# Moving the four low-rank preparation steps behind six layer steps in a single-core transformer block

### What is the reference?

```
h = x + attention(chain1(x, style))        # alibi, causal softmax, output product
c = chain2(h, style)                       # layers 1 to 4 on groups of 4 batches
A_g = sum_n gate[g, n] * lora_A[n]         # per group of 4 batches, also B_g
y = h + c @ ffn_kernel + bias + (c @ A_g.T) @ B_g.T + (c @ A_s.T) @ B_s.T
```

### Which lines change?

LORA.0, which stood between PV.7 and OUT.7, LORA.1, which stood between L4.2 and L4.3, and LORA.2 and LORA.3, which stood before L1.4, now stand together behind L3.4. L2.4, L2.5, L1.6 and L3.4, which stood behind Y.1, now stand before the block, and AX.0, Y.0, AX.2 and Y.1 directly behind it. All steps keep their instructions. Since every engine follows the list, the copies of the low-rank factors and the split of the feed-forward weights (which VectorE does in LORA.1) move with it, as do the bank assignments.

```diff
-        order += of(0, "PV.7") + of(1, "LORA.0") + of(0, "OUT.7")
-
-        order += of(1, "L4.2 LORA.1 L4.3 LORA.2 LORA.3 L1.4 AX.0 Y.0 AX.2 Y.1 L2.4 L2.5 L1.6 L3.4 L2.6 Y.2 L2.7 "
+        order += of(0, "PV.7 OUT.7")
+
+        order += of(1, "L4.2 L4.3 L1.4 L2.4 L2.5 L1.6 L3.4 LORA.0 LORA.1 LORA.2 LORA.3 AX.0 Y.0 AX.2 Y.1 L2.6 Y.2 L2.7 "
                        "L4.4 L4.5 Y.3 AX.4 L3.6 Y.4 L4.6 L4.7 Y.5 AX.6 Y.6 Y.7")
```

### Where does the old version spend its time?

One profiled execution on the slowest core, in us unless ns is written; L12 is line 12 of the kernel. 1 busy time (PEld: TensorE's weight loads), 2 busy tenths in 40 slices (PEclk: granted clock), 3 DMA queues, 4 the chain that ended last, 5 costly groups with the idle time before them and its releaser, 6 DMA issues.

```text
span 378.6 us, 6181 instructions
## 1 busy us (share of the span) xinstructions
PE 346.8 (92%) x2400; PEld 225.7 (60%) x2400; DVE 294.9 (78%) x504; ACT 141.3 (37%) x322; POOL 133.7 (35%) x153
## 2 busy tenths in 40 slices
PE   4999879999999999998697698999989999999996
PEld 3234629873696748967496235338479854375673
DVE  4778997168786999599999999999997735567461
ACT  1337570156953018300103025877440063550500
POOL 5322672808019630478005607232364000033000
PEclk9879998999999999999899699999999999999999
DMA  7838210000000001000300001028110011000001
GB/s 223 336 108 301 89 45 13 0 2 0 2 2 0 30 0 58 2 2 2 104 28 2 1 28 57 0 64 321 70 57 29 2 56 57 1 28 29 28 29 55
DMA packets 15581, 21.39 MB, mean 56 GB/s; under 512 B 2112, under 2 KB 10304, under 8 KB 15040
## 3 DMA queue, kind: packets, MB, share of 16 engines
q1 hardware_dynamic: 15264, 17.39, 13.7%
q10 hardware_dynamic: 288, 3.61, 2.4%
HBM read 16.79 MB, written 4.19 MB: 55 GB/s over the span
## 4 chain that ended last, share of the span: by engine, by line
PE 54%; DVE 31%; ACT 5%; DMA 4%; issue 3%; POOL 1%; SPq 1%; POOLq 0%; ACTq 0%; DVEq 0%
PE acc L576 18%; PE acc L541 6%; PE acc L495 6%; DVE pblk L1133 5%; PE acc L557 3%; PE acc L476 3%; DMA lbT<-in_lora_bT 3%; PE acc L479 2%; ACT z1b L710 2%; DVE S L1120 2%; PE acc L608 2%; PE acc L659 2%; PE acc L509 2%; DVE taps L968 2%; PE acc L635 2%
## 5 line engine op out<-in xcount | busy, mean ns | idle before, releaser
L816 POOL TENSOR_TENSOR km<-kT,const 128x1024 f32<-128x1024 f32 x32 | 63.0, 1970 | 77.3 <-DVE kT L1092 59.4
L710 ACT ACTIVATE z<-acc,tabB,tabA 128x128 f32<-128x128 f32 x176 | 64.8, 459 | 45.0 <-PE acc L495 23.1
L1133 DVE STREAM_TRANSPOSE pblk<-S 32x512 f32<-32x512 f32 x64 | 45.0, 703 | 1.2
L860 POOL TENSOR_TENSOR z<-z,edge 32x4 f32<-32x4 f32 x16 | 5.2, 324 | 110.3 <-DVE z L1048 56.3
L710 ACT ACTIVATE z1b<-acc,tabB,tabA 128x128 f32<-128x128 f32 x64 | 23.3, 476 | 54.7 <-PE acc L479 54.7
L576 PE MATMUL acc<-cH,wH 128*128 128x256 f32 x128 | 38.0, 297 | 5.8 <-DVE cL L1070 5.8
L541 PE MATMUL acc<-t,z 128*128 128x128 f32 x256 | 39.2, 276 | 0.1
L576 PE MATMUL acc<-cH,wL 128*128 128x256 f32 x128 | 37.6, 294 | 0.0
L576 PE MATMUL acc<-cL,wH 128*128 128x256 f32 x128 | 37.5, 293 | 0.0
L635 PE MATMUL acc<-woT,oT 128*128 128x512 f32 x64 | 31.9, 645 | 6.1 <-ACT oT L774 6.1
L541 PEld LDWEIGHTS acc<-t,z 128*128 128x128 f32 x256 | 34.3, 192 | 4.0 <-issue 3.6
(11 more groups left out here) (144 smaller groups left out, 727.4 us busy)
## 6 DMA issues: line engine op xcount, KB each, us to landing
wqkvT<-in_w_qkvT ACTq DMA_DIRECT2D x1, 3072.0 KB, 10.1
xp<-in_xph SPq DMA_DIRECT2D x8, 256.0 KB, 4.6
xres<-in_x SPq DMA_DIRECT2D x8, 256.0 KB, 4.9
scratch<-xs SPq DMA_DIRECT2D x8, 256.0 KB, 2.0
xp<-scratch SPq DMA_DIRECT2D x32, 64.0 KB, 2.1
out<-xs SPq DMA_DIRECT2D x8, 256.0 KB, 2.0
woT<-in_w_outT SPq DMA_DIRECT2D x1, 1024.0 KB, 7.4
kff<-in_ffn_w SPq DMA_DIRECT2D x1, 1024.0 KB, 4.9
```

The lines of the kernel that those rows point to most:

```text
L710: last = nc.scalar.activation(dst[:, b, pad:pad + M], a[:, M * b:M * b + M], ACT.Identity, bias=tabB[:, layer, at:at + 1], scale=tabA[:, l ...
L816: tt(km[:, t], kT[:, t, g % 2, :].unsqueeze(1).broadcast_to((128, 8, 128)), mask, ALU.mult).then_inc(km_ready[t], 1)
L1133: last = v.transpose(pblk[q, r2, :, 32 * b:32 * b + 32], S[q, g % 2, 512 * r2:512 * r2 + 512].rearrange("p (h k) -> p h k", k=C))
```

### How long did it take before?

| | |
|---|---|
| time, median of 3 runs | 380.63 us (378.29 to 382.49) |
| span of the profiled execution | 378.6 us |
| TensorE matmul busy | 346.8 us, 92% |
| VectorE busy | 294.9 us, 78% |
| ScalarE busy | 141.3 us, 37% |
| GpSimd busy | 133.7 us, 35% |
| mean granted TensorE clock | 0.973 |

### Faster or slower?

The edit cost 2.9% of the run time.

| | before | after |
|---|---|---|
| time, median of 4 runs each | 380.16 us (378.29 to 382.49) | 391.65 us (390.65 to 392.14) |
| ratio, 95% interval | | 1.029 (1.023 to 1.034) |
| span of the profiled execution | 378.6 us | 389.8 us |

What follows compares the result with a forecast made beforehand. TensorE, almost never idle where the change acts, was taken to bound the time by work plus waits. Waits of 4.1 (OUT.7, L4.2), 3 (L2.4) and 0.3 (AX.0) sum to 7.4 us; 380.6 + 7.4 = 388.0 us, range 384.5 to 392.0.

Steps and rivals of the forecast that it cites:

- a fall of the clock: Idle stretches of TensorE at 274 to 284 us might drop the granted clock to 0.50, for some 3 us more.
- OUT.7 starts later behind PV.7 than LORA.0 did: Behind PV.7, OUT.7 waits for oT, ready at 276.7, so it starts about 0.8 us later than LORA.0 did.
- L4.2 waits for VectorE's halo: Behind OUT.7, ending near 280.4, L4.2 needs the halo that VectorE finishes at 283.6: 3.2 us of idling.
- L2.4 waits directly behind L1.4: L2.4's input passes ScalarE (1.3 us), then three short VectorE copies (1.5 us): about 3 us of new waiting.
- AX.0 waits directly behind LORA.3, less the old wait there: AX.0 waits about 0.9 us for a VectorE copy, while some 0.6 us of waiting there before goes: 0.3 us.
- The way in which the time could have ended on the other side: VectorE relieved early, new waits vanish, later covered waits give about 2 us: 378.5 us; faster by over 1%: 0.03.

### Why was the prediction right, and what it left out of the sum?

The prediction was slower by 7.4 us, to 388.0 us; measured was slower by 11.5 us, to 391.65 us. Direction and mechanism (waits that the low-rank steps had covered now lie open) held, and the range (384.5 to 392.0) held the time near its upper end; the central value was 3.7 us low. Of that, 1.7 us is a fall of the clock that was left out of the sum, and 1.6 us of the profiled span arose ahead of the change, where it stays unexplained.

**The main cause** is that four low-rank steps, some 17 us of TensorE work that needed nothing from its neighbours, no longer cover two places at which the layer and attention steps must wait for ScalarE and VectorE. With one low-rank step put back between PV.7 and OUT.7 the kernel took 386.9 us; with one put between L1.4 and L2.4 instead, 386.3 us; with one in each of the two places and the rest still late, 381.1 us, against 380.3 us for the kernel before in the same session and 391.65 us, in an earlier session, with the block whole and late. With one step put where TensorE did not wait it took 392.5 us. So two steps in the right places bring back 10.6 of the 11.5 us, while neither the lateness of the rest nor breaking up the block matters by as much as 1 us. Each uncovered place costs 4.7 or 5.4 us by these runs.

Point by point, by the profiled executions:

| term | forecast us | measured us |
|---|---|---|
| OUT.7 starts later behind PV.7 than LORA.0 did | 0.8 | 2.85 - 1.94 = 0.91 |
| L4.2 waits for VectorE's halo | 3.2 | 3.06 |
| L2.4 waits directly behind L1.4 | 3.0 | 3.10 |
| AX.0 waits directly behind LORA.3, less the old wait there | 0.3 | 0.83 - 0.60 = 0.23 |
| clock fall behind the wait of L2.4 | named as a risk, not in the sum | 5.37 - 3.63 = 1.74 |
| sum | 7.3 | 9.04 |

- *OUT.7 and L4.2.* The prediction read from the timeline that oT (the attention output as ScalarE copies it for OUT.7) and the halo (the part of z3 that VectorE copies for L4.2) come at their old times, because the queues of ScalarE and VectorE up to there are unchanged. They did: counted from PV.7's start, oT was there after 4.8 us in both kernels, and the halo after 11.7 us before and 11.6 us after. The prediction took the halo's time as given. The traces show what goes with it: the copy takes 3.50 us beside a GpSimd subtraction of 4.50 us (it splits lbT for LORA.2), and the next copy of the same form 0.42 us with GpSimd idle. In the traces of all six kernels the long copy lasted 3.34 to 4.03 us, depending on when it started, and always ended 0.28 or 0.29 us behind that subtraction. So the wait of L4.2 ends where the GpSimd step ends. The GPSIMD Engine Reference of the Trainium skill (8. Key points) says that GpSimd shares its SBUF interfaces with VectorE, with contention for VectorE instructions in a 2-port perf mode or with two SBUF inputs. The six traces are in line with the sharing, with 3.34 to 4.03 against 0.42 us; no run shows in which mode the copy ran, and none took the overlap away. In the kernel after, LORA.2 needs the result of that subtraction only at 323 us, so a later start of it might shorten this wait; that was not tried.
- *L2.4.* It reads what two other engines make of the step directly ahead of it and waits for both: ScalarE's first four pieces, then three copies of VectorE. The forecast of 3.0 us met 3.10.
- *The clock, the term that was put at nothing.* The prediction named a fall of the clock as a risk of some 3 us in the idling at 274 to 284 us and left it out of the sum. In the profiled execution the clock stayed at 1.00 there, and the fall came behind the wait of L2.4 instead: the granted clock went from 1.00 to 0.50 (2.4 to 1.2 GHz), and L2.4 with L2.5 took 1.74 us longer. With one low-rank step back between PV.7 and OUT.7, which left 1.2 us as the only idling shortly ahead, the fall came just the same, and with a step in front of L2.4 it did not, so it belongs to that wait. In the kernel with LORA.0 where TensorE did not wait there were two falls in one execution, 2.64 us for the first (8.24 against 5.60 us for L4.2 and L4.3) and 1.74 us for the second. With three new waits of about 3 us, one fall belonged in the sum. The page "TensorE: Matmul & The Clock Gate" of the Trainium skill (The two states you'll see, in Part 1) has the array either at 1.2 GHz after idling or at 2.4 GHz when busy. The windows agree on the two levels, 0.50 and 1.00; not every wait of this length brought the lower one.
- *The rest.* From PV.7's start to the end the profiled execution took 116.3 us against 106.7 before, 9.6 us more; 9.0 of them are in the table, and the other 0.5 is further matmul time, probably at the waits, where the profile only models the ends of matmuls. Another 1.6 us of the difference of the two spans lay ahead of PV.7, where both kernels have the same order. In the kernel after, four pairs of small matmuls from 13 us on started 0.85 us apart in place of 0.43, while the windows show a clock of 1.00. Four other kernels with the same order up to there were 0.0 to 0.9 us later than the kernel before at the first key product; this one was 1.8 us later. Why it was late there stays open; it isn't shown to belong to the change. The medians differ by 11.5 us, between the 9.6 us of the execution with one fall and the 12.3 us of the one with two falls (LORA.0 where TensorE did not wait: 119.0 us from PV.7's start to the end, against 106.7 us in the kernel before). How often an execution has one or two was not counted.

The way in which the time could have ended on the other side, VectorE relieved of low-rank copies so that halo and z1 come early, did not show: VectorE was at its halo copy until 285.1 us, and its low-rank copies and splits of the old order came only behind that.

### What carries over to other kernels?

When a stage is bound by one in-order engine that looks fully busy, work that depends on nothing nearby is what covers the round trips through the other engines; before moving it, list for each place that it leaves which wait it covered, as the time from the preceding step's end to the slowest input of the next one (here 3.2 and 3.0 us were read so and 3.06 and 3.10 measured), and add the clock fall that such a wait can bring (here 1.7 us). The place counts, not the amount: two of the four steps, 5.8 us each in two gaps, were worth as much as the whole block in its old places, within 0.7 us, and one step where TensorE did not wait brought nothing back. Where a wait is set by another engine anyway, a slower clock ahead of it need not cost anything: with OUT.7 at half clock (6.58 us in place of 3.67) the next step still started 6.7 us behind OUT.7's start. So falls should be charged where TensorE itself carries the chain.

### What did the runs show of the hardware?

- The length of the idling alone did not decide whether the clock fell. It fell within or right behind idle stretches of 1.83 us (one step in each gap), 2.86 us, 3.10 us, 3.11 us and 3.42 us, and did not at stretches of 1.94 us (the kernel before), 2.81 us, 2.85 us and 3.06 us.
- LORA.0's products, whose weights the kernel reads with a stride of four elements, were no slower at the low clock. LORA.0's 24 matmuls of 256 columns took 5.88 us with their first part at clock 0.51 and 5.86 us at full clock in the kernel before. Their weight loads lasted 0.33 us each and filled the time without a gap, so it is likely that they, and not the array, set the pace; the contiguous weight loads of LORA.2 lasted 0.19 us. That the stride makes the loads long was not tested on its own. The matmuls of L2.4 and L2.5, by contrast, took 1.74 us more. Work like LORA.0's is a good filler behind a wait.
- VectorE's 64x512 copy ended 0.28 or 0.29 us behind a GpSimd subtraction in each of six traces, whether it had started 0.8 us or 1.8 us after it, and so lasted 3.34 to 4.03 us in place of 0.42.
